# Dense feed-forward of layer 0: the addition of the rounding constant goes from VectorE, four tiles at a time, to GpSimd, tile by tile

### What does this kernel compute?

```python
def _fp8(x):
    return x.astype(jnp.float8_e4m3fn).astype(jnp.float32)

g = _qlinear(qx, sx, sc, w_gate, up_reorder_index, out_idx=down_reorder_index)
u = _qlinear(qx, sx, sc, w_up, up_reorder_index, out_idx=down_reorder_index)
t = jax.nn.silu(g) * u
qt, st, sct = _reorder_quantize_x(t, down_reorder_index)   # scale_x = max|row| / 448; qx = _fp8(row / scale_x)
y = _qlinear(qt, st, sct, w_down, down_reorder_index)
x = x + jnp.tanh(g_ffn[0]) * y
```

### What was edited?

DVE no longer adds the constant to the elements: it signals once the constant is formed. POOL waits for that signal, adds the constant for the four tiles of the quarter, one instruction of 112 x 704 each, and then subtracts it for the four tiles, as before. POOL's loop over the quarters is written out, because each subtraction now also waits for a fixed count of POOL's own additions.

```diff
@@ round_tiles(q), on VectorE
                 chain.mark(v.tensor_scalar(magic.bitcast(U32), value.bitcast(U32), EXP_BITS, None,
                                            ALU.bitwise_and))
                 chain.settle()
-                chain.mark(v.tensor_scalar(magic, magic, FP8_LEAST, FP8_MAGIC, ALU.max, ALU.mult))
-                chain.settle()
-                v.tensor_tensor(value, value, magic, ALU.add).then_inc(rounding, 1)
+                v.tensor_scalar(magic, magic, FP8_LEAST, FP8_MAGIC, ALU.max, ALU.mult).then_inc(rounding, 1)
@@ the GpSimd program
             g.wait_ge(consts, 1)
-            with g.Fori(0, NT // 4) as q:
+            for q in range(NT // 4):
                 g.wait_ge(rounding, q + 1)
                 for n in range(4):
                     t = 4 * q + n
+                    g.tensor_tensor(tile(k.hidden, t), tile(k.hidden, t), tile(k.gate, t), ALU.add
+                                    ).then_inc(hid_done, 1)
+                for n in range(4):
+                    t = 4 * q + n
+                    g.wait_ge(hid_done, NT + t + 1)
                     g.wait_ge(turned_read, t + 1)
                     g.tensor_tensor(k.q_hidden[:, n % 2, 0:INNER], tile(k.hidden, t), tile(k.gate, t),
                                     ALU.subtract).then_inc(rounded, 1)
```

### What did one profiled run look like?

One profiled execution on the slowest core, in us unless ns is written; L12 is line 12 of the kernel. 1 busy time (PEld: TensorE's weight loads), 2 busy tenths in 40 slices (PEclk: granted clock), 3 DMA queues, 4 the chain that ended last, 5 costly groups with the idle time before them and its releaser, 6 DMA issues. The chain is left out here.

```text
span 3265.4 us, 88342 instructions
## 1 busy us (share of the span) xinstructions
PE 2867.9 (88%) x34652; PEld 2067.8 (63%) x34652; DVE 2355.4 (72%) x3424; ACT 2119.1 (65%) x2820; POOL 1264.3 (39%) x720
## 2 busy tenths in 40 slices
PE   4899999999999999964449899999999999999839
PEld 2466666666666666643234677777777777777729
DVE  4566666666666666658876788888878888888646
ACT  3677777777777777732334676666666666667626
POOL 2222222222222222223430555555555555555522
PEclk8899999999999999976669999999999999999969
DMA  4333333332333333230013211111111111111054
GB/s 103 76 77 80 77 78 79 77 80 72 79 79 79 79 79 79 70 107 0 0 32 147 104 51 51 51 51 52 51 52 45 50 51 52 51 52 47 1 179 140
DMA packets 137840, 225.51 MB, mean 69 GB/s; under 512 B 22323, under 2 KB 98645, under 8 KB 136153
## 3 DMA queue, kind: packets, MB, share of 16 engines
q1 hardware_dynamic: 134905, 214.79, 23.3%
q0 software_dynamic: 2528, 5.05, 0.5%
HBM read 117.78 MB, written 22.27 MB: 43 GB/s over the span
## 5 line engine op out<-in xcount | busy, mean ns | idle before, releaser
L2301 POOL TENSOR_TENSOR probs_lo<-probs,probs_hi 125x896 f16<-125x896 f32 x384 | 735.3, 1915 | 659.4 <-ACT probs_hi L2120 659.4
L2114 ACT ACTIVATE probs<-shifted,mask_bias 125x896 f32<-125x896 f32 x384 | 400.2, 1042 | 404.5 <-DVE shifted L2161 380.2
L1062 DVE TENSOR_REDUCE maxima<-psum 112x1 f32<-112x496 f32 (+1 forms) x1024 | 509.7, 544 | 170.7 <-PE psum L841 167.5
L2225 DVE CUSTOM_DVE_ANT_0 masked<-psum,bias_row 128x1500 bf16<-128x1500 f32 x224 | 385.3, 1720 | 169.8 <-PE psum L1969 161.5
L1169 POOL TENSOR_TENSOR kc<-kc,krs 128x1536 f32<-128x1536 f32 x64 | 220.3, 3442 | 738.0 <-ACT krs L999 738.0
L2016 PE MATMUL psum<-rows_hi,probs_hi 125*128 125x129 f16 x2688 | 478.3, 221 | 19.3 <-DVE rows_all L2169 8.4
L2020 PE MATMUL psum<-rows_hi,probs_lo 125*128 125x129 f16 x2688 | 477.1, 221 | 0.0
L2018 PE MATMUL psum<-rows_lo,probs_hi 125*128 125x128 f16 x2688 | 476.3, 220 | 0.0
L2161 DVE TENSOR_TENSOR shifted<-psum,shift 125x896 f32<-125x896 f32 x384 | 417.3, 1087 | 47.2 <-PE psum L2001 46.4
L1015 ACT ACTIVATE probs<-psum 124x896 f32<-124x896 f32 x384 | 354.9, 924 | 135.5 <-PE psum L827 135.4
L2120 ACT ACTIVATE probs_hi<-shifted,mask_bias 125x896 f16<-125x896 f32 x384 | 394.3, 1027 | 0.0
(11 more groups left out here) (399 smaller groups left out, 5664.9 us busy)
## 6 DMA issues: line engine op xcount, KB each, us to landing
key_stack<-key_hi SPq DMA_DIRECT2D x512, 96.0 KB
key_stack<-key_lo SPq DMA_DIRECT2D x256, 96.0 KB
rows<-in_ctx_dram SPq DMA_DIRECT2D x32, 750.0 KB
bias_row<-bias_scratch SPq DMA_DIRECT2D x32, 750.0 KB, 4.1
rows_raw<-in_ctx_dram SPq DMA_DIRECT2D x96, 248.0 KB
w<-in_L_ffn_w_dram SPq DMA_DIRECT2D x16, 1024.0 KB, 10.1
q_hi_scratch<-q_stage_hi SPq DMA_DIRECT2D x4, 1792.0 KB, 5.7
q_lo_scratch<-q_stage_lo SPq DMA_DIRECT2D x4, 1792.0 KB, 10.1
```

Of the source, the lines that this page charges most:

```text
L1062: last = v.tensor_reduce(k.maxima[:, m, c:c + 1], k.bank(maxima_bank(m, b), (0, TT), hi - lo, lo), AX.X, ALU.max)
L2114: a.activation(k.probs[j % 2][0:CH1, :, :].rearrange("p h c -> p (h c)"), src, ACT.Exp, bias=bias, scale=SCALE1 / (UP * UP)).then_inc(p_do ...
L2225: v.tensor_tensor_reduce(k.masked[:, :, :], shared(3, (0, P), SPAN1), k.bias_row[:, :, :], 1.0, -3e38, ALU.add, ALU.max, k.max_f[:, m:m + ...
L2301: g.tensor_tensor(k.probs_lo[j % 3][:, :], k.probs[j % 2][0:CH1, :, :].rearrange("p h c -> p (h c)"), k.probs_hi[j % 3][:, :], ALU.subtrac ...
```

### What were the times without the change?

| | us |
|---|---|
| median of 3 runs | 3266.1 (3265.81 to 3267.85) |
| the profiled execution | 3267.14 |
| its span in the trace | 3265.4 |
| PE busy | 2867.9 (88%) |
| DVE busy | 2355.4 (72%) |
| ACT busy | 2119.1 (65%) |
| POOL busy | 1264.3 (39%) |

### What did the forecast say?

The prediction took VectorE to bound the quantising stretch before the change. Its terms by quarters, -0.3, +5.9, +3.2 and +7, made +15.8 us, taken as +15, for 3281 us, between 3276 and 3286; slower 0.93.

### Did it help?

The kernel needs nearly the same time, 0.25% more.

| | us |
|---|---|
| changed kernel, median of 10 runs | 3274.84 (3272.36 to 3276.93) |
| kernel before, median of 10 runs | 3265.95 (3262.93 to 3269.2) |
| ratio after / before | 1.0025, 95% interval 1.0017 to 1.0033 |
| span of the profiled execution, after | 3272.1 |
| the quantising stretch before, in the trace | 70.05 (1603.58 to 1673.63) |

The change makes the kernel slower: by 8.9 us from median to median, and by 5.6 to 10.8 us by the ratio's interval times the median of before. The stretch from the first search for maxima to the last residual addition grew by 10.06 us, at a mean granted TensorE clock of 0.61 in it before and 0.62 after, so the clock is not what made it longer. The stretch is the better measure for the experiments.

The account below looks back on a forecast made before the run.

Parts of the forecast that it names:

- That VectorE bounds the stretch before: Quantising stretch, 1603.6 to 1673.6 us: VectorE works almost without a gap, GpSimd waits 34 of 70 us; 12.4 us leave VectorE.
- That VectorE cannot keep its gain: Joints between quarters: the down product waits until GpSimd adds four tiles (6.7 us) and subtracts one, holding VectorE at that residual.
- That the two engines shut each other out: VectorE's constants in the stretch: 1.63 us beside an idle GpSimd, 2.97 us beside a working one.
- The sum, +15.8 us, taken as +15: Whole quantising stretch: the chain's changes by quarters total +15.8 us, taken as +15 because engines excluding each other may cost less.
- -0.3, +5.9, +3.2 and +7 us: Chain to first residual tile -0.3; to second quarter's residuals 22 for 16.1 us; third 18.7 for 15.5; end 19 for 12.2.
- shut-outs: VectorE and GpSimd holding each other up; after the last constants, four additions including this were put at 8 us.
- The tail, +7 us: After the last constants: four additions (8 us) ahead of four subtractions (7.1 us) and closing work, 19 us for 12.2.
- The way it might have ended faster: GpSimd's additions run under VectorE's maxima and residuals: 12.4 us saved, less 7 at the end, some 3260 us; chance 0.03.

### Why was the prediction right in direction and too high in size?

The main cause of the slowdown: the change moved 12.4 us of additions from VectorE to GpSimd, which needs 26.8 us for them (16 of 1.675 us), and GpSimd, which had waited for 34 of 70 us, became the engine that paces the stretch. With the addition left out on both engines the stretch took 57.27 us, with it on VectorE 70.05, with it on GpSimd 80.11. So VectorE's gain was real (12.8 us), and GpSimd's additions cost 22.8 us. That GpSimd's load sets the length shows where its additions were shortened: in the changed kernel with TensorE multiplying a quarter's last tile ahead of the next quarter's first transposes, the stretch took 77.60 us; with each addition cut by a quarter as well, 6.7 us of work in all, it took 71.70.

- **That VectorE bounds the stretch before, and that its additions are on the path.** Right: taking them away without putting them anywhere gave 12.8 us.
- **That VectorE cannot keep its gain, because the down product of a quarter's last tile waits on TensorE behind a subtraction that now waits behind four additions.** The waits are there: VectorE stood 24.1 us for products, 7.0 us the longest. But they are for the most part where GpSimd's load shows, not a cost of the order itself. With TensorE's order turned so that this product comes first, the waits at the two middle joints between quarters were gone and the stretch was 2.5 us shorter only (77.60 us), since GpSimd then worked 63.15 us without a gap; with additions and subtractions interleaved it was 2.05 us shorter. Of the 10.06 us about 2.5 are the order's, and 7.55 stay with TensorE's order turned.
- **That the two engines shut each other out.** Right for the constants: four subtractions took 6.67 us undisturbed and 9.40 us with two of VectorE's 1.62 us instructions and a residual addition in between. The Trainium skill's page "SBUF — State Buffer", section "Who interferes with whom", says that a VectorE instruction in a two-port mode and a GpSimd instruction contend, and whichever issues first holds the shared ports for its whole instruction; a VectorE instruction with two SBUF inputs contends with a GpSimd instruction that reads SBUF. The 1.63 and 2.97 us of the same VectorE instruction beside an idle and a working GpSimd agree.
- **The sum, +15.8 us, taken as +15.** This is the step that failed: the path was right, its terms too large. By quarters the prediction had -0.3, +5.9, +3.2 and +7 us, and the trace has -1.04, +3.95, +1.53 and +5.62, together 10.06. The one term whose parts it gave was mis-sized in its shut-outs: four additions with the residual tiles in between were put at 8 us, which leaves 1.3 us for the shut-outs beside 6.7 us of additions, and they took 7.1 us, which leaves 0.4. Each residual addition of VectorE (0.42 us alone) costs GpSimd only about 0.14 us (7.11 us less four times 1.675, over three), not its whole duration. In the last quarter, put at 19 us and measured at 17.82, that is 0.9 of the 1.2 us. For the second and the third quarter the prediction gave only the totals, 22 and 18.7 us; they measured 20.08 and 17.02. Four additions took 7.11 us in these too, but how much the prediction had allowed for them there, and so what else was too large, stays open.
- **The time.** 3281 us with a lower bound of 3276 was forecast, 3274.84 measured. The stretch's own +10.06 us on the median of before gives 3276.0; the last 1.2 us lie outside the stretch. With the right stretch the forecast would have stood at the edge of its range, not in its middle.
- **The tail, +7 us: four additions ahead of four subtractions with nothing to run under.** Right in kind, 5.62 us in size. With only the last quarter's addition put back on VectorE, the stretch from that quarter's first held residual to the end was back at 12.17 us (12.20 before, 17.82 with the change), and the whole stretch was 2.5 us shorter.
- **The way it might have ended faster, additions hidden under VectorE's maxima and residuals, some 3260 us.** It did not come about, with any of the orders tried. The first quarter's additions did run under VectorE's maxima and constants (8.00 us from 1612.20 us on, VectorE busy from 1611.95 to 1621.67), but GpSimd had 53.6 us of tile work in all (32 of 1.675 us), started 10.35 us into the stretch and, in the run in which it worked without a gap, had 4.1 us of other engines' work behind its last subtraction. That is 68.05 us, only 2 us under the 70.05 of before, with no gap and no shut-out; with that run's shut-outs, 9.5 us, it is 77.6.

### What carries over to other kernels?

Before work is moved to an engine that waits for half of a stretch, add up that engine's whole string after the move, at its own price per element and with the instructions of the other engine that it will exclude. Here the start (10.35), the tile work (53.6) and the end (4.1) alone were 68.05 us against a stretch of 70.05, so with that start and end at best 2 us could be won, and 9.5 us of shut-outs made it 77.6. Those 9.5 us are read from a run and not worked out ahead; an order that avoids them was not tried. GpSimd's two-input instruction costs 2.2 times VectorE's (1.675 us against 3.09 / 4 us a tile). Whether a smaller part of the additions would have paid was not tried; with three quarters of each on GpSimd and the rest left out altogether the stretch was still 71.70 us. A wait that appears on another engine after such a move may only be the load seen from the other side: turn the order that makes the wait, and see whether the time comes back.

### What did the runs show of the hardware?

- A short VectorE instruction that falls between two of GpSimd's delays GpSimd by less than its own duration: a 0.42 us addition by about 0.14 us, and a 1.62 us constant by about 1.37 us (in the changed kernel one subtraction beside one took 3.04 us instead of 1.67). VectorE can lose more: the same 0.42 us addition lasted 1.27 to 1.50 us in places amid GpSimd's string.
- Even a VectorE instruction on 4 elements a row can be caught: scaling the inverse maxima took 1.59 us beside a working GpSimd and 0.17 us beside an idle one.

```profile
1615.56 1.59 DVE L1683 TENSOR_SCALAR inv_t<-inv_t 112x4 f32<-112x4 f32 x1
...
1643.85 0.17 DVE L1683 TENSOR_SCALAR inv_t<-inv_t 112x4 f32<-112x4 f32 x1
```

- The GpSimd additions reach 1.675 us for 704 elements a row, 2.2 times VectorE's 0.77, a quarter of its 3.09 us for 2816. The Trainium skill's page "GPSIMD Engine Reference", section "Elementwise — side-by-side cycle accounting", gives a ratio of 1.96 for an addition of 2048 f32 elements; this case's is somewhat higher.
